# Image statistics of a vision tower moved across the first attention

### Which function is being tuned?

```python
concat = jnp.concatenate((x, lu, ru, ld, rd), axis=1)      # x and four shifts
mean = jnp.mean(concat, axis=(1, 2, 3), keepdims=True)     # image statistics
var = jnp.var(concat, axis=(1, 2, 3), keepdims=True)
normed = (concat - mean) * jax.lax.rsqrt(var + EPS) * gamma[None] + beta[None]
y = conv(normed, W, stride=8) + b                          # 13 x 13 tokens
...
h = concat([cls_tok, tokens])
h = h + graph_conv(layernorm(h))                           # two GCN layers, Wp
...
hx = layernorm(layernorm(h))
q, k = l2norm(hx @ Wq), l2norm(hx @ Wk); v = hx @ Wv       # 2 heads of 64
y = softmax(causal(q @ k.T)) @ v @ Wo
gate = softmax(y @ gate_W + gate_b)
eo = gelu(y @ W1[e] + b1[e]) @ W2[e] + b2[e]               # 8 experts, FF 512
h = h + sum_e(gate[e] * eo)
```

### What was edited?

- The three parts of `sums_rest` go from steps 62 to 64, where VectorE reached them ahead of the last gamma products, to late steps 66 to 68, behind the last convolution step.
- The scaling of k (`kn`) goes from late step 73 to 65, and three of VectorE's weight folds (`FOLD_LO`) from 69, 77, 77 to 65, 69, 70.
- `image_stats` of the 56 images goes from ahead of the first scores to behind them, into a PSUM bank of `eo_ps`; the second pair of scores waits for the folds and no longer for the moments, and the values for images 2 and 3 wait for the moments.
- `image_moments` goes between the first two `maxima`, and `image_factors` from slot 4 of the first expert turn to behind the second `maxima`.

```diff
--- before.py
+++ after.py
@@ -73,7 +73,7 @@
 GRAPH_0 = {"plain": 24, 0: 24, 1: 24, 2: 24, 3: 24, "h2": 29, "mean2": 27, "dev2": 32, "sq2": 26, "var2": 30,
            "roots2": 37, "cast": 35, "hx": 38, "hx_lo": 39}
 QK_0 = {"q": 41, "sums_q": 44, "k": 47, "sums_k": 51, "root0": 58, "root1": 59, "root2": 60, "wide": 58,
-        "cast": 62, "kn": 73}
+        "cast": 62, "kn": 65}
 FIRST_1 = {"fix0": 29, "fix1": 30, "fix2": 39, "fix3": 46, "mean": 44, "dev": 49, "sq": 45, "var": 46,
            "root0": 52, "root1": 52, "root2": 53, "cast": 50, "xn": 57, "xn_lo": 58, "edges": 54, "relu0": 51,
            "relu1": 52, "relu2": 55, "relu3": 55}
@@ -88,13 +88,12 @@
 ALONE = 4
 PE_PREP = {4: 2, 13: 3, 14: 4, 22: 5}
 DVE_PREP = {1: 1, 4: 2, 14: 3, 22: 5, 23: 6, 24: 7, 25: 8, 35: 9}
-DVE_SUMS = {62: 0, 63: 1, 64: 2}
+DVE_SUMS = {66: 0, 67: 1, 68: 2}
 ACT_PREP = {1: 3, 13: 4, 15: 5, 25: 6}
 ACT_SQUARES = {4: 2, 7: 3, 14: 4, 25: 5, 26: 6, 28: 7, 37: 8, 41: 9, 43: 10, 45: 11, 48: 12, 49: 13}
-IMG_SLOT = 4
 FOLD_PE = {0: 27, 1: 30, 2: 35, 3: 41, 4: 59, 5: 59, 6: 68, 7: 69}
 FOLD_HI = {0: 26, 1: 31, 2: 37, 3: 41, 4: 56, 5: 60, 6: 70, 7: 73}
-FOLD_LO = {0: 36, 1: 36, 2: 42, 3: 46, 4: 64, 5: 69, 6: 77, 7: 77}
+FOLD_LO = {0: 36, 1: 36, 2: 42, 3: 46, 4: 64, 5: 65, 6: 69, 7: 70}
 W2_ROW = 10
 ONE_HOT = (10, 0, 3, 3)
 MASKED = -1e30
@@ -947,8 +946,8 @@
                     pe.wait_ge(half_ready, g * E)
                 if b == 2 and later:
                     pe.wait_ge(tmp_ready, g * E)
-                if b == 0 and not later:
-                    pe.wait_ge(tok_done, 2 * NP)
+                if b == 2 and not later:
+                    pe.wait_ge(img_step[1], 3)
                 for k in range(2):
                     t = 2 * b + k
                     for n, (x_part, w_part) in enumerate(((xh_h, wv_h), (xh_l, wv_h), (xh_h, wv_l))):
@@ -970,7 +969,7 @@
                 if later:
                     hidden_read(g - 1, SLOTS - 2 + m)
                 elif m == 1:
-                    pe.wait_ge(img_step[1], 3)
+                    pe.wait_ge(fold_lo, E)
                 for b in (2 * m, 2 * m + 1):
                     ps = score_ps_at(b)
                     for c in range(2):
@@ -1022,6 +1021,8 @@
                 if not later:
                     for m in range(NB // 2):
                         scores(g, m, later)
+                    pe.wait_ge(tok_done, 2 * NP)
+                    image_stats(1, BZ, eo_ps[:, 1, 0:2 * BZ])
                 graph_of("plain", 0)
                 for b in range(NB):
                     values(g, b, later)
@@ -1142,8 +1143,6 @@
                     prepare(PE_PREP[n])
             for n in LATE:
                 chain(n)
-            pe.wait_ge(fold_lo, E)
-            image_stats(1, BZ, hid_ps[1][:, 1, 0:2 * BZ])
             pe.wait_ge(tok_done, 2 * NP - 2)
             attention(0, False, True)
             with pe.Fori(1, G - 1) as g:
@@ -1468,8 +1467,10 @@
 
             def attention(g, later, ahead):
                 if not later:
-                    for m in range(NB // 2):
-                        maxima(g, m)
+                    maxima(g, 0)
+                    image_moments(1, BZ, eo_ps[:, 1, 0:2 * BZ])
+                    maxima(g, 1)
+                    image_factors(1, BZ, BA)
                 normalise(g, 0)
                 values_out(g, 0)
                 normalise(g, 1)
@@ -1561,8 +1562,6 @@
             def ffn(g, successor=True, ahead=True, later=True):
                 for slot in range(SLOTS + LAG):
                     expert_slot(g, slot, later)
-                    if not later and slot == IMG_SLOT:
-                        image_factors(1, BZ, BA)
                     if successor and 0 <= slot - SLOTS < NB // 2:
                         maxima(g + 1, slot - SLOTS)
                     for step in steps_in(GATE_SLOTS, slot):
@@ -1601,11 +1600,10 @@
                 chain(n)
                 if n in DVE_PREP:
                     prepare(DVE_PREP[n])
+            for n in LATE:
                 if n in DVE_SUMS:
                     sums_rest(DVE_SUMS[n])
-            for n in LATE:
                 chain(n)
-            image_moments(1, BZ, hid_ps[1][:, 1, 0:2 * BZ])
             attention(0, False, True)
             dve.wait_ge(tok_done, 2 * NP)
             ffn(0, later=False)
```

### Where does the old version spend its time?

One profiled execution on the slowest core, in us unless ns is written; L12 is line 12 of the kernel. 1 busy time (PEld: TensorE's weight loads), 2 busy tenths in 40 slices (PEclk: granted clock), 3 DMA queues, 4 the chain that ended last, 5 costly groups with the idle time before them and its releaser, 6 DMA issues.

```text
span 1457.8 us, 31164 instructions
## 1 busy us (share of the span) xinstructions
PE 1415.5 (97%) x10945; PEld 982.8 (67%) x10945; DVE 1215.5 (83%) x2576; ACT 1106.4 (76%) x1880; POOL 290.9 (20%) x293
## 2 busy tenths in 40 slices
PE   8998899999999999999999999999999999999997
PEld 5665667676676677676676677676676767676665
DVE  7886898888888888889788888889888888887765
ACT  5343678787878888887878878888878878878766
POOL 2124032131301212131301212131301112130101
PEclk9999999999999999999999999999999999999999
DMA  8796232434333332424233332424342332424334
GB/s 263 180 237 128 105 61 30 121 43 109 45 107 46 80 73 29 124 38 114 39 108 45 93 60 29 124 38 115 40 113 38 100 53 33 120 38 116 49 99 57
DMA packets 40771, 125.54 MB, mean 86 GB/s; under 512 B 5792, under 2 KB 6048, under 8 KB 38560
## 3 DMA queue, kind: packets, MB, share of 16 engines
q0 software_dynamic: 22464, 55.81, 26.3%
q1 hardware_dynamic: 18128, 69.28, 13.2%
q10 hardware_dynamic: 144, 0.01, 0.0%
HBM read 68.98 MB, written 50.48 MB: 82 GB/s over the span
## 4 chain that ended last, share of the span: by engine, by line
PE 74%; DVE 10%; DMA 7%; issue 5%; ACT 2%; DVEq 0%; POOL 0%; SPq 0%; POOLq 0%; ACTq 0%
PE pair L1094 25%; PE pair L1059 22%; PE pair L829 9%; PE pair L816 4%; DMA area<-gate_scratch 3%; DVE area L1537 3%; PE pair L1007 3%; PE pair L924 2%; PE pair L980 2%; PE pair L995 2%; DMA area<-area 2%; PE pair L955 1%; DVE area L1550 1%; DMA gate_scratch<-gt_t 1%; ACT area L672 1%
## 5 line engine op out<-in xcount | busy, mean ns | idle before, releaser
L667 ACT ACTIVATE area<-pair,pack_b_sb 128x680 f32<-128x680 f32 x512 | 423.5, 827 | 180.6 <-PE pair L1059 180.5
L1537 DVE TENSOR_TENSOR area<-area 128x680 f16<-128x680 f32 x512 | 454.0, 892 | 110.1 <-ACT area L672 104.1
L1059 PE MATMUL pair<-area,ws 128*128 128x340 f16 x3072 | 530.7, 308 | 5.5 <-ACT area L667 2.8
L1094 PE MATMUL pair<-area,ws 128*128 128x340 f16 x3072 | 526.8, 307 | 6.9 <-DVE area L1550 3.8
L1094 PEld LDWEIGHTS pair<-area,ws 128*128 128x128 f16 x3072 | 290.2, 98 | 160.6 <-DVE area L1550 26.4
L1059 PEld LDWEIGHTS pair<-area,ws 128*128 128x128 f16 x3072 | 292.4, 97 | 155.0 <-ACT area L667 8.3
L672 ACT ACTIVATE area<-pair,pack_b_sb 128x680 f16<-128x680 f32 x384 | 316.2, 824 | 0.0
L498 POOL DMA_DIRECT2D tower_out<-area x128 | 114.2, 892 | 997.3 <-DVE area L1550 943.4
L1550 DVE SCALAR_TENSOR_TENSOR area<-pair,pack_b_sb,area 128x340 f32<-128x340 f32 x256 | 133.9, 565 | 10.2 <-PE pair L1094 8.5
L633 ACT ACTIVATE area<-pair,nbias,root 85x85 f32<-85x85 f32 (+1 forms) x256 | 112.5, 466 | 0.2
L455 POOL TENSOR_TENSOR area<-area 128x680 f16<-128x680 f32 x56 | 89.2, 1601 | 45.3 <-ACT area L596 43.0
(11 more groups left out here) (238 smaller groups left out, 1758.5 us busy)
## 6 DMA issues: line engine op xcount, KB each, us to landing
tower_out<-area POOLq DMA_DIRECT2D x128, 340.0 KB, 4.7
area<-gate_scratch SPq DMA_DIRECT2D x16, 1360.0 KB, 9.9
area<-gate_scratch SPq DMA_DIRECT2D x16, 1020.0 KB, 7.1
area<-cells SPq DMA_DIRECT2D x16, 392.0 KB, 8.7
area<-cells POOLq DMA_DIRECT2D x14, 392.0 KB, 6.5
area<-area POOLq DMA_DIRECT2D x14, 392.0 KB, 6.3
tower_out<-ht SPq DMA_DIRECT2D x16, 340.0 KB, 2.3
area<-gate_scratch SPq DMA_DIRECT2D x16, 340.0 KB, 4.4
```

Of the source, the lines that this page charges most:

```text
L667: nc.scalar.activation(two(hid[slot % NHID]), halves(hid_ps[slot % 2]), ACT.Gelu_apprx_tanh, bias=col(COL_B1 + slot)).then_inc(hid_ready, 1)
L1059: last = mm(hid_ps[slot % 2][:, j, 0:TH], lhs[:, w], rhs[:, j * TH:(j + 1) * TH], start=(i == 0), stop=(i == 2))
L1094: last = mm(eo_ps[:, j, 0:TH], lhs[:, w], rhs[:, j * TH:(j + 1) * TH], start=(m % CH == 0 and i == 0), stop=(m % CH == CH - 1 and i == 2))
L1537: v.tensor_tensor(hl[slot % NPART], hid[slot % NHID], hh[slot % NPART], ALU.subtract).then_inc(hlo_ready, 1)
```

### How fast was the old version?

| | before |
|---|---|
| time, median of 3 runs | 1461.5 us (1458.69 to 1461.71) |
| the profiled execution's own time | 1459.82 us |
| its span | 1457.8 us |
| TensorE busy | 1415.5 us (97%) |
| VectorE busy | 1215.5 us (83%) |
| ScalarE busy | 1106.4 us (76%) |
| GpSimd busy | 290.9 us (20%) |
| mean granted TensorE clock | 0.993 |

### What was expected?

VectorE, not TensorE, was taken to bound the kernel where the change acts. 2.6 us ahead of the attention + 3.9 in the first expert turn = 6.5 us, so 1461.5 becomes 1455.0 us, 8 times in 10 between 1451.0 and 1459.0.

### Did it help?

New time over old: 0.9954, so close to no change.

The changed kernel takes 1455.23 us (median of 11 runs, 1452.6 to 1457.93); the kernel before, measured beside it, 1462.03 us. The ratio is 0.9954 with a 95% interval of 0.9943 to 0.9966, that is 6.7 us less (5.0 to 8.3).

What follows compares the result with a forecast made beforehand.

Steps and rivals of the forecast that it cites:

- an earlier first normalisation: Ahead of the attention: gamma products run inside VectorE's DMA wait, first normalisation begins near 147.6 instead of 150.25, giving 2.6 us.
- That VectorE, and not TensorE, bounds the stretch ahead of the attention: Before the first attention: VectorE is the limit, standing 9.27 us for the last accumulating DMA with two gamma products behind.
- That the DMA's landing starts the new chain: Before the attention: DMA lands no earlier, at 132.7; VectorE then runs almost without a gap, k's scaling and fold to 133.8.
- The step between the first and the second maxima: On VectorE ahead of the attention: statistics from TensorE and moments take 1.4 us between maxima of 1.5 us each.
- The turn: First expert turn: without the factors, wait and slow products of 4.4 us together go; 3.9 us of it stay as gain.
- the gates' round trip through DRAM: First expert turn: this trip (7.4 us in the next turn) becomes the limit, some 0.5 us behind.
- The way to the other side: Attention: TensorE's new gaps lower its clock, 8.64 us of work doubles, 2.6 us is lost, time 1466.2 us; slower: 0.04.
- ScalarE was no limit: Ahead of the first normalisation: ScalarE does not limit, as its first exponentials start five us earlier.

### Why was the prediction right, and what of it was off?

The forecast was 6.5 us faster, 1455.0 us; measured were 6.7 us (5.0 to 8.3) and 1455.23 us. Two terms made the forecast: 2.6 us from an earlier first normalisation, ahead of the attention, and 3.9 us from the first expert turn, which the factors left. Both held in size. Some steps under them did not, and part of the agreement is luck, as said below.

**Main cause.** In the kernel before, VectorE waited 9.27 us for the last accumulating DMA with the gamma products of the last two convolution steps behind that wait. TensorE therefore stood 3.50 us, did its last convolutions at a granted clock of 0.63, in 4.55 us, and folds, first scores and maxima all came late. The change puts only the row sums behind the wait; the same convolutions then took 2.65 us. In the changed kernel with the row sums alone put back, the wait returned (8.99 us) and 4.2 of the 6.7 us were lost. With both places of the row sums tried beside every place of the other two parts, the row sums behind the last products (with k's scaling and the folds moved too in all but the last pair) made the kernel faster by 2.2, 2.7, 4.2 and 4.2 us, and VectorE's last fold ended 8.55 us after TensorE's last untouched work in all four kernels that had them there, against 11.77 to 14.23 us in the other four. The place of the statistics comes next: put back alone ahead of the first scores they cost 2.0 us in the times, which the intervals alone do not separate from nothing, and 2.7 us in the trace, with TensorE idle for 3.65 us where the changed kernel has its first scores. With the factors alone put back into the turn the kernel was still 5.8 us faster than before (3.7 to 8.0). The gain is thus mainly that of row sums and statistics together, ahead of the attention.

**That VectorE, and not TensorE, bounds the stretch ahead of the attention: right for the changed kernel, half right for the one before.** Counted from TensorE's last untouched work, the first normalisation came 18.67 us later in the kernel before and 16.27 us later in the changed one. That is 2.4 us where 2.6 were forecast (the pieces of the forecast add up to 147.7 us, where it says 147.6). But the chain that ended last in the kernel before went over TensorE for 6.3 us between the gamma products and the last fold (4.55 us of convolutions and 1.73 us of folds), and the forecast gave the slow convolutions no term. How long they stay slow differs from one execution to the next: in a second trace with the same code up to there (the kernel with the factors moved alone) the convolutions took 5.54 us, VectorE waited 2.03 us for a fold instead of 0.61, and the first maxima came 2.2 us later. An agreement to 0.2 us against one trace of the kernel before is in part luck.

**That the DMA's landing starts the new chain: wrong in words, right in the number.** The prediction said that the DMA lands no earlier and that VectorE works on from there, with k's scaling and one fold done at 133.8 us. The changed kernel has no wait for the DMA at all. VectorE waits 3.80 us for TensorE's transposes of k's roots, which came at nearly the time at which the DMA had landed before. Scaling and fold were done at 137.10 us, which is 133.75 on the clock of the trace before.

**The step between the first and the second maxima: too small.** Statistics and moments were put at 1.4 us. The first bias (the step behind the maxima) ended at 144.86 us and the second maxima began at 146.87, so it took 2.0 us. The scores and the statistics just ahead ran slowly (1.53, 0.80 and 0.61 us, where the kernel before had 1.12, 0.49 and 0.47), at a granted clock of 0.75 between 143.5 and 150.3 us. In the same kernel with the factors put back these products were still at full clock and the step took 1.1 us. VectorE's other pieces came within 0.2 us of the forecast: row sums 5.2 for 5.1, the two folds 1.2 for 1.4, the factors 2.95 for 3.0.

**The turn: right in place and size, wrong in what limits it next.** TensorE's wait of 3.00 us ahead of the query products is gone, and the 1.88 and 1.31 us of products behind it are at full clock. From the first normalisation to the sixth product of the turn there were 31.18 us before and 27.19 after: 4.0 us less, 3.9 forecast. The narrower stretch from the fourth to the sixth product shows it with less around it: 8.8 to 9.5 us in the four kernels with the factors in the turn, 5.0 us in the four without. The prediction named the gates' round trip through DRAM as the next limit. What is left is a wait of TensorE of 0.21 us for a VectorE operation (175.98 us) that follows the one before it with no idle time, so there VectorE's own work is the limit; the trace shows no wait for the gates' transfer in this turn.

**How the gain was divided between the two terms: misleading.** The prediction booked the factors' 3.0 us in their new place inside the first term and called the second, 3.9 us, the factors' leaving the turn. Read so, the factors look like more than half of the gain. Their own balance by its numbers is 3.9 - 3.0 = 0.9 us. With the factors back in the turn the changed kernel lost 0.9 us; that this agrees to the tenth is chance, as the intervals do not separate it from nothing and the trace has 2.0 us. Moved alone in the kernel before they gave 2.0 us (0.4 to 3.5), since there VectorE had 1.82 us of idle time ahead of the first normalisation that the factors could fill. The gross gain ahead of the attention was 5.6 us by the same numbers; the changed kernel with the factors back in the turn measured 5.8.

**The way to the other side: it began and stopped.** The prediction feared that new gaps of TensorE would bring its clock down through the attention. TensorE's clock did fall, to a mean of 0.75 of full speed through the scores and the products behind them, but was back at 1.00 from 150.3 us on. The Trainium skill's page "TensorE: Matmul & The Clock Gate" (What's actually happening) says that the array's clock has two levels, 1.2 and 2.4 GHz, set by how busy the engine has been recently; the trace agrees in that the same sixteen score matmuls take 1.12 us at full clock and 2.01 us where TensorE had idled 3.65 us shortly before them. In the changed kernel with the row sums put back the feared step did occur: behind a wait of 2.29 us for the delayed normalisation TensorE was granted 0.52 of its clock from 153.9 to 157.2 us. And the kernel before had such a fall of its own, behind its wait for the gamma products, which the change took away.

**What was not foreseen: that two parts hang together.** With the statistics ahead of the first scores, the first maxima began 2.0 us after the last fold when the row sums were in their old place, and 3.5 us after it when they were moved, because TensorE then idled 3.65 us and did the scores slowly. With the statistics behind the scores it was 0.15 us and nothing. Each of the four is the same in two traces. So the place of the statistics is worth 1.9 us in the old order and 3.6 us in the new one. In the times row sums and statistics gave 2.2 and 1.6 us alone and 5.8 us together; the intervals are too wide to show the excess of 2.0 us there.

ScalarE was no limit in the changed kernel, as forecast (its first exponential began 4.9 us ahead of the first normalisation), though its table load stands on the way: the Trainium skill's page "ScalarE: Activation LUTs" (What ACT_TABLE_LOAD costs) gives about 1283 ns for the load, and the trace of the changed kernel agrees, with a load of 1.28 us between the first bias and the first exponential.

### What carries over to other kernels?

An engine that runs in order should not wait for a slow transfer while it still has short work that others wait for. Find the wait, list what stands behind it in program order, and move the waiting work, not the short work. Look also at what the engine that waits for the short work does afterwards: here TensorE's products behind the wait took 4.55 us instead of 2.65. When serial work is moved from one critical place to another, book its price at both places in the same term; here 3.8 to 4.0 us came back at one and 3.0 us went at the other. And the place of one part can be worth more once another has moved: test each alone and each undone. Where single traces of the same code differ by 2 us, as here behind the wait, compare a short stretch between two operations, in more than one trace.

### What did the runs show of the hardware?

- A gap of the same length was followed by a fall of the clock at different times. After a wait of TensorE of 2.19 us for the folds the second scores took 1.53 us in the changed kernel (granted clock 0.71 in the 1.4 us from their start, then 0.50) and 1.12 us in the same kernel with the factors put back, whose code up to there is the same; there the clock was 1.00 for the 1.2 us from their start and 0.50 from 142.0 to 143.2 us, about 2 us after their start. After a gap of 3.65 us they took 2.01 us in both kernels that had it, at a granted clock of 0.50 from the start.
- The first 25 us differed by 3.7 us between two profiled executions of code that is the same there: the first images' landing 6.25 and 7.11 us, the first convolution 9.33 and 12.21 us. That is half of what the change brought, so one pair of spans (3.3 us apart) would have halved the result.
